# Routed expert blocks in a loop of four, and a reordered second expert stage, in a two-layer decoder

**Profiler page.** One profiled execution on the slowest core, in us unless ns is written; L12 is line 12 of the kernel. 1 busy time (PEld: TensorE's weight loads), 2 busy tenths in 40 slices (PEclk: granted clock), 3 DMA queues, 4 the chain that ended last, 5 costly groups with the idle time before them and its releaser, 6 DMA issues. The chain is left out here.

```text
span 1936.3 us, 37160 instructions
## 1 busy us (share of the span) xinstructions
PE 1508.4 (78%) x12412; PEld 911.5 (47%) x12412; DVE 1464.1 (76%) x2543; ACT 1013.5 (52%) x1662; POOL 619.9 (32%) x619
## 2 busy tenths in 40 slices
PE   1666765999999999999996755962778669956992
PEld 0444543433333333333333744961556446644891
DVE  7888875679999989898986784436888635576674
ACT  1545553676666666666663243541666444544461
POOL 1111110234545454554520144651333200037241
PEclk9865555899999999999997857985888879957996
DMA  6920000102111111112110125552000100023334
GB/s 165 318 90 0 1 1 17 43 18 53 35 51 36 45 42 39 48 35 52 35 28 2 31 73 150 171 163 64 2 1 0 21 5 1 0 84 128 97 105 152
DMA packets 78882, 116.22 MB, mean 60 GB/s; under 512 B 12429, under 2 KB 59717, under 8 KB 78367
## 3 DMA queue, kind: packets, MB, share of 16 engines
q1 hardware_dynamic: 71007, 93.61, 17.3%
q0 software_dynamic: 7776, 21.28, 3.1%
HBM read 59.73 MB, written 40.19 MB: 52 GB/s over the span
## 5 line engine op out<-in xcount | busy, mean ns | idle before, releaser
L2495 DVE TENSOR_TENSOR lat_dsum<-lat_dsum,lat_Pb 125x896 f32<-125x896 f32 x320 | 415.4, 1298 | 59.9 <-ACT lat_Pb L2429 53.1
L2429 ACT ACTIVATE lat_Pb<-banks 125x896 f32<-125x896 f32 x384 | 331.4, 915 | 173.3 <-PE banks L2352 172.6
L2307 PE MATMUL banks<-lat_Pb,lat_kv 125*64 125x448 f32 x1536 | 331.0, 552 | 0.0
L2346 PE MATMUL banks<-lat_QH,lat_kT 128*125 128x448 f16 x768 | 183.7, 361 | 2.9 <-DVE lat_QT L2453 1.9
L2262 POOL TENSOR_TENSOR lat_kk<-lat_rot,lat_kk 125x768 f16<-125x768 f32 x32 | 71.7, 2241 | 315.5 <-ACT lat_kk L2401 315.5
L2307 PEld LDWEIGHTS banks<-lat_Pb,lat_kv 125*64 125x64 f32 x1536 | 93.1, 136 | 153.3 <-issue 152.6
L2346 PEld LDWEIGHTS banks<-lat_QH,lat_kT 128*125 128x125 f16 x768 | 89.4, 136 | 114.1 <-ACT lat_Pb L2429 89.9
L2794 POOL DMA_INDIRECT sent_outputs<-moe_yb,moe_yidx x98 | 94.6, 966 | 119.0 <-ACT moe_yb L3035 103.8
L2930 PE MATMUL banks<-moe_w2d,moe_gT 88*128 (+3 forms) x780 | 102.7, 282 | 19.0 <-DVE moe_gT L3214 15.3
L2352 PE MATMUL banks<-lat_QL,lat_kT 64*125 64x448 f16 x768 | 113.7, 375 | 0.0
L2468 DVE RECIPROCAL lat_rD<-banks 128x448 f32<-128x448 f32 x32 | 94.3, 2946 | 1.9 <-PE banks L2318 1.9
(11 more groups left out here) (421 smaller groups left out, 3258.7 us busy)
## 6 DMA issues: line engine op xcount, KB each, us to landing
moe_xb<-sent_rows SPq DMA_DIRECT2D x49, 257.0 KB, 2.9
lat_raw<-in_ctx_dram SPq DMA_DIRECT2D x32, 375.0 KB
moe_arena<-sent_outputs SPq DMA_DIRECT2D x16, 512.0 KB, 7.5
sent_rows<-zero SPq DMA_DIRECT2D x1, 7453.0 KB, 49.8
lat_QH<-lat_QT SPq DMA_DIRECT2D x64, 112.0 KB, 2.3
lat_QL<-lat_QT SPq DMA_DIRECT2D x64, 112.0 KB, 2.3
sent_rows<-zero SPq DMA_DIRECT2D x1, 5140.0 KB, 66.9
sent_outputs<-zero SPq DMA_DIRECT2D x1, 4096.0 KB, 40.5
```

The source lines that it names most:

```text
L2307: ins = nc.tensor.matmul(ps[u * DC:(u + 1) * DC, 4 + par, 0:8 * T], kv[:, par, tt, :], Pb[:, tt % NPB, u, :], start=tt == 0, stop=tt == KT ...
L2346: nc.tensor.matmul(ps[0:KP, 2 * u + tt % 2, 0:8 * T], kT[:, par, tt, 0:KP], queries(QH, u), start=True, stop=False)
L2429: nc.scalar.activation(Pb[:, slot:slot + 2, u, :], ps[0:KP, 2 * u:2 * u + 2, 0:8 * T], ACT.Exp, scale=1.0 / QSCALE).then_inc(exp_done, 1)
L2495: ins = nc.vector.tensor_tensor(dsum[:, par], dsum[:, par], Pb[:, tt % NPB], ALU.add)
```

**Timings so far.**

- median of 3 runs: 1946.49 us (1938.36 to 1946.7)
- the profiled execution's own time: 1938.04 us
- its span: 1936.3 us
- TensorE busy (matmul): 1508.4 us, 78%
- VectorE busy: 1464.1 us, 76%
- ScalarE busy: 1013.5 us, 52%
- GpSimd busy: 619.9 us, 32%
- second expert stage, from its normalization to the end: 1717 to 1936 us
- TensorE busy from 1740 to 1760 / 1760 to 1800 us: 10.64 / 32.60 us
- TensorE busy from 1800 to 1860 us: 60.00 us, granted clock 1.00
- TensorE busy from 1210 to 1290 us (first expert stage, routed blocks): 80.00 us, granted clock 1.00

**Task.**

```python
gate = xt @ Wr + br                      # 7 scores per token
_, ids = top_k(gate + gate_bias, 2)      # two routed experts per token
probs = softmax(gate masked to ids)
u  = einsum('nh,ehi->eni', xt, Wup) + bup[:, None, :]
g  = silu(einsum('eni,eij->enj', u, Wgate) + bgate[:, None, :]) * u
eo = einsum('enj,ejh->enh', g, Wdown) + bdown[:, None, :]
out = einsum('ne,enh->nh', probs, eo)
su = xt @ Wsu + bsu                      # the shared expert, for all tokens
out = out + (silu(su @ Wsg + bsg) * su) @ Wsd + bsd
```

**Patch.** It has four parts. (1) In both stages, most of the routed rounds run in a hardware loop with four rounds in its body, on TensorE, ScalarE and VectorE; what was a number known to the program is now a register, and the expert's number is loaded from the table in each function that uses it. (2) The kept outputs have four buffers in place of three. (3) In the second stage the first shared block's inward product and its split come ahead of the ranking product, the second's amid the weight splits, and the remaining weights are split one expert per round. (4) There the product that adds the output biases (combine weights x `bd`) is one float16 product with the three terms stacked on the contraction, in place of a float32 one, and the combine weights are turned in float16.

```diff
+def over_blocks(eng, body, n_all, first, last):
+    for n in range(first):
+        body(n, n % 4)
+    fours = (last - first) // 4
+    with eng.Fori(0, fours) as j:
+        for q in range(4):
+            body(j * 4 + (first + q), (first + q) % 4)
+    for n in range(first + 4 * fours, n_all):
+        body(n, n % 4)
+
+def within(n, low, high):
+    return not isinstance(n, int) or low <= n < high
+
+def below(n, high):
+    return isinstance(n, int) and n < high
...
-        yb = sb("yb", [P, 3, 2, D])
+        yb = sb("yb", [P, 4, 2, D])
...
-            bd, brow = sb("bd", [NE, D]), sb("brow", [P, 2, NR])
-            cwall, cwT = sb("cwall", [P, NT, NE]), sb("cwT", [NE, NT * P])
+            BK = 2 * 32 + NE
+            bd, brow = sb("bd", [BK, D]), sb("brow", [P, 2, NR])
+            bd16 = sb("bd16", [BK, D], F16)
+            cwall, cw3 = sb("cwall", [P, NT, NE]), sb("cw3", [P, NT, BK], F16)
+            cwT = sb("cwT", [BK, NT * P], F16)
...
+        LOOP = (NS + 4, N - 2)
...
-                sp.dma_start(bd[:], t["moe1_bd"]).then_inc(small, 16)
+                sp.wait_ge(bd_zeroed, 1)
+                for r in (0, 32, 64):
+                    sp.dma_start(bd[r:r + NE], t["moe1_bd"]).then_inc(small, 16)
...
             @block.tensor
...
+                def weights_of(w, b):
+                    if below(b, 0):
+                        return w[:, 0]
+                    e = pe.value_load(tab[0:1, ds(b, 1)], min_val=0, max_val=NR)
+                    return w[:, ds(e, 1)]
...
-                        if gated and b < 0:
-                            r = n * BN + h * P
-                            ins = nc.tensor.matmul(dst, cwT[:, r:r + P], bd[:], start=False, stop=True)
+                        if gated and below(b, 0):
+                            at_row = n * BN + h * P
+                            ins = nc.tensor.matmul(dst, cwT[:, at_row:at_row + P], bd16[:], start=False,
+                                                   stop=True)
...
-                inward(0)
-                for n in range(N):
-                    inward(n + 1)
-                    turn(n + 2 - NS)
+                def body(n, r):
+                    inward(n + 1, (r + 1) % 4)
+                    turn(n + 2 - NS, (r + 2) % 4)
                     if gated:
-                        gates(n)
-                        outward(n - 1)
+                        gates(n, r)
+                        if below(n, 1):
+                            turn_weights()
+                        outward(n - 1, (r + 3) % 4)
                     else:
-                        outward(n)
+                        outward(n, r)
+
                 if gated:
-                    outward(N - 1)
+                    inward(0, 0)
+                    rank_tokens()
+                else:
+                    rank_tokens()
+                    inward(0, 0)
+                over_blocks(pe, body, N, *LOOP)
+                if gated:
+                    outward(N - 1, (N - 1) % 4)
...
             @block.scalar
...
+                def rest(n):
+                    each = 1 if gated else 3
+                    if below(n, NE):
+                        for e in range(RAW + each * n, min(RAW + each * n + each, NE)):
+                            high(e)
...
+                units(0, 0)
                 if gated:
+                    nc.scalar.activation(bd16[:], bd[:], ACT.Copy, scale=WSCALE).then_inc(bd_high, 1)
+                    for e in range(1, RAW):
+                        high(e)
+                        if e == 1:
+                            units(1, 1)
                     act.wait_ge(to_exp, 1)
                     nc.scalar.activation(cws[:], cws[:], ACT.Exp).then_inc(exp_done, 1)
...
             @block.vector
...
                 nc.vector.tensor_tensor(m16[:], first[:], second[:], ALU.add).then_inc(m_made, 1)
+                if gated:
+                    low_inward(0, 0)
...
-                    for e in range(1, RAW):
-                        low(e)
+                    low(1)
+                    low_inward(1, 1)
+                    low(2)
+                    third = slice(64, 64 + NE)
+                    dve.wait_ge(bd_high, 1)
+                    nc.vector.scalar_tensor_tensor(bd16[third], bd[third], WSCALE, bd16[third], ALU.mult,
+                                                   ALU.subtract).then_inc(bd_made, 1)
                     dve.wait_ge(exp_done, 1)
```

More of the change, by code:

```diff
@@ L132, in setup @@
     k["rows_sent"] = [ctx.enter_context(nc.semaphore(f"rows_sent_{c}")) for c in range(2)]
-    k["y_sent"] = [ctx.enter_context(nc.semaphore(f"y_sent_{s}")) for s in range(3)]
+    k["y_sent"] = [ctx.enter_context(nc.semaphore(f"y_sent_{s}")) for s in range(4)]
     k["zeroed"], k["nzero"] = ctx.enter_context(nc.semaphore("scratch_zeroed")), 48
@@ L2690, in experts @@
         y_out = k["y_sent"]
-        y_before = [32 * len(range(s, block_count(0), 3)) * layer for s in range(3)]
+        y_before = [32 * len(range(s, block_count(0), 4)) * layer for s in range(4)]
         picked_in = [sem(f"picked_loaded_{q}") for q in range(4)]
-        nsmall = 80 if gated else 32
-        uses = [len(range(s, NBLK, 3)) for s in range(3)]
+        nsmall = 112 if gated else 32
+        uses = [len(range(s, NBLK, 4)) for s in range(4)]
+        LOOP = (NS + 4, N - 2)
         def load_raw(sp, e):
@@ L2735, in _ @@
                     load_rows(n)
-                for s in range(3):
+                for s in range(4):
                     sp.wait_ge(y_out[s], y_before[s] + 32 * uses[s])
@@ L2825, in _, with rank_tokens @@
                 score(NT - 1)
[L2827 to L2841, removed]
+                def rank_tokens():
+                    pe.wait_ge(m_made, 1)
+                    pe.wait_ge(consts, 10)
+                    at = 5 * 512
+                    mf = m16[:].rearrange("p i e -> p (i e)")
+                    nc.tensor.matmul(flat[:, at:at + NR], below16[:], mf[:, 0:NR], start=True, stop=True)
+                    nc.tensor.matmul(flat[:, at + NR:at + (NT + 1) * NR], ones16[:], mf[:, 0:NT * NR],
+                                     start=True, stop=False)
+                    nc.tensor.matmul(flat[:, at + NR:at + NT * NR], below16[:], mf[:, NR:NT * NR],
+                                     start=False, stop=False)
+                    for i in range(2, NT + 1):
+                        ins = nc.tensor.matmul(flat[:, at + i * NR:at + (NT + 1) * NR], ones16[:],
+                                               mf[:, 0:(NT + 1 - i) * NR], start=False, stop=i == NT)
+                    ins.then_inc(ranked, 1)
+                def weights_of(w, b):
[3 more added lines that the diff above has]
+                    return w[:, ds(e, 1)]
                 def product(dst, w, rhs):
@@ L2851, in product, with inner, inward @@
                     return ins
-                def inward(n):
-                    if n >= N:
+                def inner(w, b, i):
+                    w = weights_of(w, b)
+                    return w[:, :, i] if below(b, 0) else w[:, :, :, i].rearrange(
+                        "p o u c f -> p (o u) c f")
+                def inward(n, r):
+                    if not within(n, 0, N):
                         return
                     b = n - NS
-                    if n == 0:
+                    if below(n, 1):
@@ L2858, in inward @@
                         pe.wait_ge(copied, NT)
                         pe.wait_ge(w_split, 2)
-                    if b == 0:
+                    if isinstance(b, int) and b == 0:
                         pe.wait_ge(tab_made, 1)
                         pe.wait_ge(w_split, 2 * NE)
-                    if b >= 0:
-                        expert[b] = pe.value_load(tab[0:1, b:b + 1], min_val=0, max_val=NR)
+                    w = inner(w2i, b, 0)
+                    if not below(b, 0):
                         pe.wait_ge(xT_made, b + 1)
-                    if n >= 2:
-                        pe.wait_ge(u_made if gated else h_made, (2 if gated else 1) * (n - 1))
@@ L2876, in inward, with gates @@
-                    product(n % 2, w, rhs).then_inc(u_done if gated else h_done, 1)
-                def gates(n):
-                    b = n - NS
+                        return xTb[:, r % 2, 2 * v + c, :]
+                    product(r % 2, w, rhs).then_inc(u_done if gated else h_done, 1)
+                def gates(n, r):
+                    w = inner(w2i, n - NS, 1)
                     pe.wait_ge(uh_made, n + 1)
                     pe.wait_ge(ul_made, n + 1)
[L2882 to L2886, removed]
@@ L2888, in turn @@
-                def turn(b):
-                    if not 0 <= b < NBLK:
+                    if not below(n, 2):
+                        pe.wait_ge(s_made, (n - 1) * 2)
+                    product(2 + r % 2, w, lambda v, c: uT2[:, r % 2, v, c, :]
+                            ).then_inc(h_done, 1)
+                def turn(b, r):
+                    if not within(b, 0, NBLK):
```

(168 more changed lines are left out.)

97 lines of the change are left out of this document (35 added, 62 removed).

**Outcome.** The kernel now needs 1.6% more time.

| | before | after |
|---|---|---|
| median | 1943.94 us (8 runs) | 1973.61 us (7 runs) |
| ratio, 95% interval | | 1.0159 (1.0142 to 1.0175) |
| profiled execution, its span | 1938.04 us, 1936.3 us | 1969.21 us, 1967.3 us |
| TensorE busy (matmul) | 1508.4 us | 1513.5 us |
| VectorE / ScalarE / GpSimd busy | 1464.1 / 1013.5 / 619.9 us | 1464.8 / 1017.1 / 619.1 us |

One of the 8 runs before, of 1995.99 us, was in a slower state of the chip, and the ratio leaves it out.

A forecast was written before the change was run, and what follows sets the result against it. The path was taken to wait for GpSimd's 32 row scatters, then for routed blocks where TensorE has no gaps. Scatters -3, bias product -3.7, clock +3.1, so about -4 us: 1942 us, range 1931 to 1954.

The forecast's parts named there:

- The loads of the expert's number are hidden, because TensorE's queue runs ahead of the array: Routed blocks, TensorE's queue: two more loads per second-stage block, one more in the first, about 0.31 us each, expected hidden.
- The prediction's own way to a slower result: Both expert stages: loads and loop register work drain TensorE's queue; 69 more loads add 21 us, 1963 us; slower chance 0.20.
- Loops cost nothing, as those of earlier stages show no gap: Routed rounds of both stages: no cost counted for loops, since earlier stages' loops show no gap where they jump back.
- The shared blocks of the second stage run ahead and then wait for the scatters: Second stage: shared blocks start some 14 us earlier, then TensorE waits over 20 us for rows; nothing that counts removed.
- The scatters gain 3 us, as VectorE's weight splits are spaced: GpSimd's row scatters, second stage: one split per block avoids the 5.54 us scatter, estimated 3 us back.
- The bias product in float16 saves 3.7 us in the three shared blocks left: Second stage, behind the scatter: bias product 0.69 to 0.11 us, outward step 2.76 to about 1.53 us, 3.7 us saved.
- The idle wait brings the clock down, for 3.1 us: Second stage, after TensorE's wait for rows: lower granted clock, groups of 2.77 us instead of 1.48, costing 3.1 us.

**Why the prediction was wrong.**

The main cause of the slowdown, 1.0159 times the time before (1.0142 to 1.0175), is that TensorE loads the expert's number from the table anew for each step of a routed block: 118 loads instead of 49. The queue that feeds TensorE can't take them in beside its other work in the time of a round, so the array runs dry. Put into the kernel before by themselves, with nothing else of the change, these loads made it 22.9 us slower (1967.41 against 1944.54 us). Taken out of the kernel after, with its loops kept, they gave back 30.0 us (1973.61 to 1943.58 us).

Loads and loops in one table; "used again" means that a loaded number stays in its register for the block's later steps, with the loops only within one iteration:

| median of the kernel after, us | every load kept | numbers used again |
|---|---|---|
| with the loops | 1973.61 | 1943.58 |
| unrolled | 1957.2 | 1938.3 |

The prediction was 1942 us, with a range of 1931 to 1954 us. Its steps one by one:

- **The loads of the expert's number are hidden, because TensorE's queue runs ahead of the array.** This is the step that failed. One load per block was hidden; two or three are not. The queue does run ahead: in the kernel before, in the second stage, the load started at 1852.9 us and the products that use it at 1854.70 us. But that lead is made up again within each round only if the queue needs less time for a round than the array does, and the prediction did not add up the queue's work. It took a load as 0.31 us, the time of the load instruction alone; with its register operation and its assertion it spans about 0.6 us. With each of the 118 loads in the kernel before done twice, it took 2047.05 us, and each further load cost 0.68 to 0.69 us. A round of the second stage has two more, 1.37 us of queue time, and grew by 0.79 us (4.38 to 5.17); one of the first has one more, 0.68 us, and grew by 0.35 us (3.07 to 3.42). So, as an estimate from these differences, the queue had about 0.6 and 0.3 us to spare per round before the change. The prediction's own way to a slower result, with a chance of 0.20, had this mechanism: 69 more loads at 0.31 us, 21 us. That is close to the 22.9 us that the loads alone cost, but by luck, as two errors offset each other: too low a price per load, and nothing taken off for the spare time. It also put the loop's register work at nothing.
- **Loops cost nothing, as those of earlier stages show no gap.** Wrong here. The loops cost 16.4 us with every load kept (12.0 us between the two profiled executions) and 5.3 us when the numbers were used again. The earlier stages say nothing of a round whose queue is full: from 470 to 990 us, for one, TensorE has no wait in the kernel before. With the queue relieved, rounds inside an iteration were as fast as unrolled ones (3.07 to 3.13 us and 4.37 to 4.38 us), and the loss was nearly all in the round that begins an iteration, 0.73 to 0.79 us in the first stage and 1.0 to 1.4 us in the second. That round loads one or two numbers again. The first iteration, which no jump precedes, lost as much as the later ones in the first stage (0.79 us), and 0.98 us against 1.36 and 1.34 us in the second, so the jump can account for about 0.4 us of it at most. With a full queue the loop's register arithmetic shows too: in the kernel after the rounds of the loops took 3.75 and 5.61 us on the mean, against 3.42 and 5.15 us for the same rounds unrolled. A jump taken held TensorE's queue for 0.21 us, the one that leaves a loop for 0.08 us. The Trainium skill, "Runtime: NRT & Kernel Launch", section "Instruction fetch mechanics", says that a taken branch to a page outside the window of fetched instructions stalls the engine; with jumps of 0.21 us no run here shows such a stall.
- **The shared blocks of the second stage run ahead and then wait for the scatters.** Right in kind, with the sizes off: TensorE waited 15.56 us (1.04 before) for the first routed rows, where over 20 had been said. The first shared product came 8.5 us ahead of the first scatter, 3.0 us before the change, so it started 5.5 us earlier and not 14. None of this time shortened the way to the first routed block.
- **The scatters gain 3 us, as VectorE's weight splits are spaced.** The gain is there, and the reordering brings it: from the first scatter to the first turned block the kernel before and the two with loads added to it took 55.6 to 56.5 us, each with one scatter of 5.5 us, and the four kernels with the reordering 52.3 to 53.1 us, with none over 2.1 us. In the profiled execution of the kernel after 2.5 of the 3.4 us lie between the starts of the first and the last scatter. That the spacing of the splits did it, and not another part of the reordering, is argued and not shown.
- **The bias product in float16 saves 3.7 us in the three shared blocks left.** Right: a round with such a block falls from 5.84 to 4.60 us, 3 x 1.24 = 3.7 us.
- **The idle wait brings the clock down, for 3.1 us.** The mechanism holds: after the wait the granted clock was 0.50 and a group took 2.77 us instead of 1.47. It cost 2.3 us (the round took 6.87 us, its neighbours 4.6), since the slow stretch was shorter, 4.7 us against 6.6 us in the first stage. In the other three kernels with the reordering, after waits as long, it cost 1.4 to 2.4 us.

Without the repeated loads and without the loops the kernel took 1938.3 us, ratio 0.9964 (0.9946 to 0.9981): the part of the forecast that concerned the second stage's order was good (a gain of about 4 us was forecast for it), and the part that took the loads and loops for free was off by 35 us.

**What to carry to other kernels.**

An engine whose array is busy without a gap has a second resource, the queue that feeds it, and its work has to be added up per round just like the array's: instructions, register operations, value loads. A value that selects an address at run time belongs in a register for all the steps that use it; three loads of it per round instead of one turned a round limited by the array into one limited by the queue. When a loop replaces unrolled code, look at which values it forces to be loaded anew before looking at the jump.

**What the runs showed of the hardware.**

- A load of one number from on-chip memory into a register of TensorE's queue takes 0.30 us by itself (the median), but 0.68 to 0.69 us of the queue with what comes along, when the queue is the limit. The Trainium skill, "Runtime: NRT & Kernel Launch", section "Instruction fetch mechanics", gives about 200 ns per register for the register loads that the runtime puts in; the kernel's own loads here take 0.30 us, and the measurement decides.
- The lead of TensorE's queue was about 1.8 us of work in the steady rounds of the kernel before (a load at 1852.9 us, the products that it serves at 1854.70 us; both starts). The Trainium skill, "TensorE: Matmul & The Clock Gate", section "Architectural detail: the array is 16× 32×32, not 1× 128×128", gives TensorE's queue a depth of 64. The lead fits under that: some 16 products with their weight loads, 32 instructions, started between the two. No run here shows the depth itself. Such a lead covered one load per round, and it can't cover a queue that needs more time than the array in every round.
- ScalarE's loads of the same number, doubled from 20 to 40, cost nothing: with them in place, and TensorE's 49 loads as before, every round of the second stage that holds routed blocks alone kept its 4.38 us.
- A jump back of a hardware loop held TensorE's queue for 0.21 us when taken and for 0.08 us when not.
